# Last layer of a four-layer conditioned sequence kernel: two pairs of strips per batch in place of four units, with redrawn instruction orders

## Chip, cores and metric

One Trainium2 chip, all 8 cores. Each core has 4 of the 32 batches and all of the weights, and the cores don't talk to one another. The metric is device time in microseconds of the slowest core. Everything is float32.

## The reference, cut to what matters

Four layers run one after the other on x of 32 x 128 x 128, with a condition vector per batch: a DiT block with 16 heads of 64 (L0), a FiLM block with one head (L1), a DiT block with 16 heads of 8 (L2), and a graph attention layer (L3), which the change is about. Cut to its core:

```python
def _gat_attention(self_feat, cond_adj, label_bias, Wq, bq, Wk, bk, Wout, bout):
    kv = self_feat[:, :20]
    qh = (self_feat @ Wq.T + bq).reshape(B, N, 16, 8)
    kh = (kv @ Wk.T + bk).reshape(B, 20, 16, 8)
    aff = jnp.einsum('bnhd,bmhd->bnhm', qh, kh) / np.sqrt(8)
    aff = jnp.where(cond_adj[:, :, None, :] > 0, aff, NEG) + label_bias[:, :, None, :]
    w = jax.nn.softmax(aff, axis=-1)
    out_t = jnp.einsum('bnhm,bmf->bnhf', w, kv)
    return jnp.einsum('bnhf,hgf->bnhg', out_t, Wout).reshape(B, N, F) + bout
# output = v + relu(self_feat + both directions' attention), adjacency and its transpose
```

## The kernel before, in words

A core works on its 4 batches as 4 groups of one batch. Each group goes through four streams of steps: front (L0 attention, letters A to D), mid (L0 MLP and L1, J to M), back (L2, S to V) and last (L3, letters b, c, d, f for batches 0, 1, 2, 3). Two more streams, s and e, prepare weights and edges. `ORDERS` holds one string of letters for each of PE, DVE, ACT and POOL: each letter lets that engine issue the next step of that stream, so the strings fix the order of the instructions of each engine. `BANK_OF` deals the 8 PSUM banks to the results in PE's order. Engines meet by semaphores: a full and a free count per bank, and a count per batch for each kind of SBUF result. An instruction that waits holds all that stand behind it on its engine.

L3 of one batch: PE sums and projects x3T (L933), DVE gates it with the condition (L1454) and writes the self features sT (L1460). PE makes queries and keys (L933, L1124), DVE scales them (L1344, L1468), POOL spreads keys and values over block-diagonal tiles kbd and kv (L752, L763). The 16 heads are 4 strips of 4 heads, a strip being 32 of the 128 partitions. One unit is one strip: 128 queries by 2 directions x 4 heads x 20 keys = 160 elements. For each unit
- PE writes scores to a bank (L1162),
- DVE multiplies them with keep (L1490, out of PSUM), adds nbias (L1493) and takes the negated maxima, 8 columns (L1495),
- POOL adds the maxima (L776), ACT takes the exponential in place (L910),
- DVE sums (L1474) and takes reciprocals (L1477), POOL multiplies with them (L772),
- PE transposes two 128 x 80 blocks (L1151), ACT copies them out, 80 x 256 (L905).

Then PE multiplies with the values' product vb (L1143), DVE adds bias, sT and x3T (L1501, L1504), PE turns the result (L927, q), ACT copies it (L913) and SP stores it. Units are numbered by the step k of `last`: in step k an engine handles unit k, k - 1, ... k - 4 depending on its place in that list, so the last layer has 9 steps u3 per batch, in a ring of 6 buffers `p3`.

Other lines that the text speaks of: L866 and L872 are exponentials and copies of L2's attention on ACT, L888 its copy rT, which waits for PE's product L1094; L837 is the gelu of all MLPs, L963 and L968 or L941 the up and down projections; L1262 writes mhT, the normalised and modulated input of an MLP; L1441 writes x3T. ACT must load a table when it changes between gelu and exponential. A matmul or a float32 product counts as two passes in the trace (x16 for 8 matmuls), a transpose as one.

## Time and profile before

| what | us |
|---|---|
| median of 3 runs | 180.57 (179.56 to 180.8) |
| the profiled execution, whole | 180.82 |
| its span, first to last instruction, slowest core (core 1) | 178.7 |
| spans of the 8 cores | 177.0 to 178.7 |
| mean granted TensorE clock of core 1 | 0.928 |
| busy: PE, weight loads, DVE, ACT, POOL | 161.2, 136.0, 134.4, 118.0, 70.7 |

The span is that of one core in one profiled execution, and the whole execution takes 2.1 us more. Busy times of different engines overlap. All positions in the rows are us from the span's start.

### The profile page before, as it was taken

The numbers are of one execution on the slowest core, as the hardware profiler recorded it, in microseconds if no ns is written. First come the engines' busy times: TensorE is split into PE (matmuls) and PEld (weight loads), VectorE is DVE, ScalarE is ACT, GpSimd is POOL, SyncE is SP. The second block draws the span as 40 slices with busy tenths as digits, with TensorE's granted clock in tenths as the row PEclk, the third lists the DMA queues.
The fourth block names the chain that finished last, engine by engine and source line by source line (L and its number), as shares of the span: only waits on it lengthen the run. The fifth ranks groups of instructions, "written<-read, shape, count | busy, mean of one in ns | idle before, by whom it ended". The sixth has DMA issues, their size and how long they took to land.

```text
span 178.7 us, 4402 instructions; the slowest of 8 cores (177.0 to 178.7 us)
## 1 busy us (share of the span) xinstructions
PE 161.2 (90%) x1435; PEld 136.0 (76%) x1435; DVE 134.4 (75%) x512; ACT 118.0 (66%) x454; POOL 70.7 (40%) x146
## 2 busy tenths in 40 slices
PE   4899999999999999999899988798998999684993
PEld 3789999998899988699777867585866888562561
DVE  1357773986798989878788876667997789899851
ACT  4004988876776798734379999639999993412642
POOL 1211397383752335523333222450521344445920
PEclk9999999996999999999999999999999999955555
DMA  3999887000000000000000000000000000000002
GB/s 57 263 289 257 233 236 252 11 0 0 4 2 4 0 2 5 0 4 0 0 0 4 2 0 5 0 0 4 0 2 4 0 5 0 0 0 0 0 4 59
DMA packets 5917, 7.63 MB, mean 43 GB/s; under 512 B 515, under 2 KB 4920, under 8 KB 5768
## 3 DMA queue, kind: packets, MB, share of 16 engines
q1 hardware_dynamic: 5896, 7.36, 14.9%
q8 instruction: 12, 0.20, 0.5%
q14 instruction: 9, 0.07, 0.1%
HBM read 7.09 MB, written 0.26 MB: 41 GB/s over the span
## 4 chain that ended last, share of the span: by engine, by line
PE 62%; DVE 14%; ACT 13%; POOL 3%; issue 3%; DMA 2%; SPq 1%; DVEq 0%; ACTq 0%
PE bank L949 9%; ACT space L866 7%; PE bank L993 5%; PE bank L985 5%; PE bank L1002 4%; PE bank L963 4%; PE bank L1019 4%; PE bank L1008 4%; PE bank L968 3%; PE bank L927 3%; PE bank L933 3%; PE bank L941 3%; PE bank L1151 3%; ACT space L872 3%; DMA x_res<-in_x 2%
## 5 line engine op out<-in xcount | busy, mean ns | idle before, releaser
L651 POOL TENSOR_TENSOR rstd<-veps,half 128x1 f32<-128x1 f32 x24 | 13.2, 548 | 40.2 <-DVE veps L1249 27.1
L702 POOL TENSOR_TENSOR space<-space,frinv 128x256 f32<-128x256 f32 x32 | 19.2, 612 | 17.9 <-DVE frinv L1289 17.6
L812 ACT ACTIVATE space<-bank,fnegmax 128x128 f32<-128x128 f32 x64 | 22.8, 376 | 3.9 <-DVE fnegmax L1284 3.7
L866 ACT ACTIVATE space<-bank,negmax 128x128 f32<-128x128 f32 x64 | 23.1, 404 | 0.0
L837 ACT ACTIVATE mhid<-bank,col 128x128 f32<-128x128 f32 x48 | 14.0, 370 | 8.8 <-PE bank L963 8.7
L949 PE MATMUL bank<-mhT,w_qkv 128*128 128x128 f32 x128 | 17.7, 288 | 0.0
L949 PEld LDWEIGHTS bank<-mhT,w_qkv 128*128 128x128 f32 x128 | 16.4, 203 | 0.3 <-issue 0.2
L866 ACT ACTIVATION_READ_ACCUMULATOR space<-bank,negmax 128x1 f32 x64 | 15.6, 244 | 0.0
L823 ACT ACTIVATE space<-bank 128x256 f32<-128x256 f32 x16 | 5.8, 387 | 14.6 <-PE bank L949 14.5
L963 PE MATMUL bank<-mhT,w_up 128*128 128x128 f32 x96 | 14.8, 286 | 0.5 <-issue 0.5
L818 ACT ACTIVATE space<-bank 128x256 f32<-128x256 f32 x32 | 11.0, 392 | 5.5 <-PE bank L1002 5.5
L1284 DVE TENSOR_REDUCE fnegmax<-bank 128x2 f32<-128x256 f32 x32 | 11.7, 416 | 3.2 <-PE bank L993 3.1
L963 PEld LDWEIGHTS bank<-mhT,w_up 128*128 128x128 f32 x96 | 12.4, 191 | 1.9 <-issue 1.3
L812 ACT ACTIVATION_READ_ACCUMULATOR space<-bank,fnegmax 128x1 f32 x64 | 13.8, 215 | 0.0
L905 ACT ACTIVATE space<-bank 80x256 f32<-80x256 f32 x16 | 5.8, 376 | 10.7 <-PE bank L1151 10.6
L1262 DVE TENSOR_SCALAR mhT<-bank,mod 128x128 f32<-128x128 f32 x24 | 9.8, 406 | 4.0 <-PE bank L927 3.6
L927 PE MATMUL bank<-ident,mz 128*128 128x128 f32 x36 | 10.6, 303 | 1.9 <-DVE mz L1255 1.1
L1002 PE MATMUL bank<-ident,space 128*128 128x128 f32 x64 | 11.7, 298 | 0.0
L1392 DVE TENSOR_REDUCE negmax<-bank 128x4 f32<-128x512 f32 x16 | 10.3, 683 | 1.0 <-PE bank L1076 1.0
L1151 PE MATMUL bank<-ident,space 128*80 128x128 f32 x32 | 8.0, 395 | 3.0 <-POOL space L772 3.0
L993 PE MATMUL bank<-space 64*128 64x128 f32 x128 | 10.5, 302 | 0.1
L776 POOL TENSOR_TENSOR space<-space,nmax 128x160 f32<-128x160 f32 x16 | 7.5, 475 | 7.4 <-DVE nmax L1495 7.4
(175 smaller groups left out, 433.3 us busy)
## 6 DMA issues: line engine op xcount, KB each, us to landing
w_qkv<-in_w_qkv SPq DMA_DIRECT2D x1, 1152.0 KB, 8.4
w_mod<-in_w_mod SPq DMA_DIRECT2D x1, 896.0 KB, 13.9
w_up<-in_w_up SPq DMA_DIRECT2D x1, 768.0 KB, 9.0
w_down<-in_w_down SPq DMA_DIRECT2D x1, 768.0 KB, 10.9
w_out<-in_L_cond_W_out SPq DMA_DIRECT2D x1, 512.0 KB, 11.8
w_l<-in_w_l SPq DMA_DIRECT2D x2, 256.0 KB, 8.8
w_raw<-in_w SPq DMA_DIRECT2D x1, 512.0 KB, 7.1
adj<-in_mask_BxSxSx_ik SPq DMA_DIRECT2D x1, 440.0 KB
```

The source lines that it names most:

```text
L651: pool.tensor_tensor(w[g].rstd[:, stat, 0:n], w[g].veps[:, stat, 0:n], half[:, 0:n], ALU.pow).then_inc(rstd_ready.of(g), 1)
L702: pool.tensor_tensor(p, p, wide(w[g].frinv[:, u, :], D), ALU.mult).then_inc(fnormed.of(g), 1)
L812: ins = act.activation(w[g].fprobs[:, u % NP, b, :], P.bank(("S", u))[:, tok(b)], ACT.Exp, bias=w[g].fnegmax[:, u, b:b + 1], accum_out=w[g ...
L837: act.activation(part.hid[:, c, 0:P.t], P.result(f"f{l}_{c}"), ACT.Gelu, bias=col[:, b1 + c:b1 + c + 1]).then_inc(P.free_sem(f"f{l}_{c}"), 1)
L866: ins = act.activation(w[g].probs[:, u % NP, i, :], P.bank(("A", u))[:, tok(i)], ACT.Exp, bias=w[g].negmax[:, u, i:i + 1], accum_out=w[g]. ...
L927: ins = pe.transpose(P.bank(result)[:, tok(b)], src[:, b, :] if len(src.shape) == 3 else src[:, tok(b)], ident[:, :])
L949: ins = pe.matmul(P.bank(result)[:, tok(j * P.n, P.n)], w_qkv[:, c * P.together + j, weights, :], w[P.g].fhT[:, 0:P.t], start=True, stop=True)
L963: pe.matmul(P.result(result), w_up[:, l, tok(c)], part.hT[:, 0:P.t], start=True, stop=True).then_inc(P.full_sem(result), 1)
L993: ins = pe.matmul(P.bank(("S", 2 * c + r))[:, tok(b)], w[g].fq[rows, c % 2, tok(b)], w[g].fk[rows, c % 2, tok(b)], start=True, stop=True)
L1002: ins = pe.transpose(P.bank(("T", u))[:, tok(b)], w[g].fprobs[:, u % NP, b, :], ident[:, :])
L1151: ins = pe.transpose(P.bank(("T3", u))[0:KS, tok(j)], w[g].p3[:, u % P3, j, :, :].rearrange("p i m -> p (i m)"), ident[:, :])
L1284: dve.tensor_reduce(w[g].fnegmax[:, u, :], P.bank(("S", u))[:, 0:TH].rearrange("p (b k) -> p b k", b=PAIR), AX.X, ALU.max, negate=True).th ...
```

## The change

The last layer's unit steps are 5 per batch instead of 9, each on two strips. Steps 0 and 1 make the scores of two strips each, two DVE products and two DVE sums of 160 elements, and then one maximum, one shift and one exponential over both strips, 320 elements. Steps 2 and 3 do one sum over 320 elements, one reciprocal of 16 columns, one product on POOL, four transposes into one bank and one copy of 80 x 512 on ACT. Step 4 multiplies with the values. `p3` holds all four strips of a batch and is no ring any more. Per batch, DVE has 14 instructions in these steps instead of 20, POOL 4 instead of 8, ACT 4 instead of 8; PE's are the same. With the step lists changed, all four strings of `ORDERS` and `BANK_OF` are new, for all layers, not only the last; of them two lines stand here.

```diff
-def end_steps(size):
-    pair = min(PAIR, size)
-    units = S4 * size // pair
+def end_steps():
     steps = [Step("sum3", 0, ["sum3"], ["sum3"]),
              Step("self3", 0, ["self3"], ["self3"]), Step("qk3", 0, ["q3_0", "q3_1", "k3"], ["q3_0", "q3_1", "k3"])]
-    for s in range(units + 5):
-        begins, ends = [], []
-        if s < size // pair:
-            begins.append(f"vb_{s}")
-            ends.append(f"vb_{s}")
-        if s >= S4 + 4 and s % S4 == 0:
-            begins.append(f"a3_{s // S4 - 2}")
-            ends.append(f"a3_{s // S4 - 2}")
-        if 0 <= s - 4 < units:
-            begins.append(("T3", s - 4))
-            ends.append(("T3", s - 4))
-        if s < units:
-            begins += [("S3", s), ("S3", s + 1)] if s % 2 == 0 else []
-            ends.append(("S3", s))
-        steps.append(Step("u3", s, begins, ends))
+    for k in range(5):
+        both = [("S3", 2 * k), ("S3", 2 * k + 1)] if k < 2 else [("T3", k - 2)] if k < 4 else ["a3"]
+        steps.append(Step("u3", k, (["vb"] if k == 0 else []) + both, (["vb"] if k == 0 else []) + both))
...
     "PE": (
-        "eAADeBADBBeACADCBDBDAADAsDDADDADAABCDADDABAADeACDCDBDDCABBAABDDCACDDABADCAAsDDABDAeDABADeDADCBCeeDDC"
...
+        "BBDADAABABDBADCDDAADABDDDADBCAADCBADseAeDAADCAADDCBDDAeADADAADeCDBBADACAADCBDBCsACDDADBDCBADBDDADDCA"
...
-            p3_size = P3 * 4 * HS * NK3
-            t.p3 = space[:, 0:NP, :].rearrange("p s k -> p (s k)")[:, 0:p3_size].rearrange("p (u j i m) -> p u j i m", u=P3, j=4, i=HS)
-            t.p3T = space[0:KS, NP:NP + S4, :]
+            t.p3 = space[:, 0:NP, :].rearrange("p s k -> p (s k)")[:, 0:S4 * 2 * KS].rearrange("p (u d i m) -> p u d i m", u=S4, d=2, i=HS)
+            t.p3T = space[0:KS, NP:NP + 2, :].rearrange("k p t -> k (p t)").rearrange("k (u d t) -> k u d t", u=S4, d=2)
...
-                        if 0 <= k - 3 < P.units:
-                            pool.wait_ge(*rinv3_ready.nth(g, k - 3))
-                            pu = unit(k - 3)
-                            pool.tensor_tensor(pu, pu, wide(w[g].rinv3[:, k - 3, 0:2 * P.pair * HS], NK3), ALU.mult).then_inc(normed3.of(g), 1)
...
+                    elif what == "u3" and k < 2:
+                        pool.wait_ge(*max3_ready.nth(g, k))
+                        pu = w[g].p3[:, 2 * k:2 * k + 2, :, :, :].rearrange("p u d i m -> p (u d i) m")
+                        pool.tensor_tensor(pu, pu, wide(w[g].nmax3[:, k, :], NK3), ALU.add).then_inc(shifted3.of(g), 1)
+                    elif what == "u3" and k < 4:
+                        pool.wait_ge(*rinv3_ready.nth(g, k - 2))
+                        pu = w[g].p3[:, 2 * k - 4:2 * k - 2, :, :, :].rearrange("p u d i m -> p (u d i) m")
+                        pool.tensor_tensor(pu, pu, wide(w[g].rinv3[:, k - 2, :], NK3), ALU.mult).then_inc(normed3.of(g), 1)
...
-                        if 0 <= k - 4 < P.units:
-                            act.wait_ge(*P.full(("T3", k - 4)))
-                            act.activation(w[g].p3T[0:KS, k % S4, 0:2 * P.pair * D], P.bank(("T3", k - 4))[0:KS, 0:2 * P.pair * D],
-                                           ACT.Copy).then_inc(P.free_sem(("T3", k - 4)), 1)
-                        if 0 <= k - 2 < P.units:
-                            act.wait_ge(*shifted3.nth(g, k - 2))
-                            pu = w[g].p3[:, (k - 2) % P3, 0:2 * P.pair, :, :]
+                        if k < 2:
+                            act.wait_ge(*shifted3.nth(g, k))
+                            pu = w[g].p3[:, 2 * k:2 * k + 2, :, :, :].rearrange("p u d i m -> p (u d i m)")
                             act.activation(pu, pu, ACT.Exp).then_inc(exp3_ready.of(g), 1)
+                        elif k < 4:
+                            act.wait_ge(*P.full(("T3", k - 2)))
+                            act.activation(w[g].p3T[:, 2 * (k - 2):2 * (k - 2) + 2, :, :].rearrange("k u d t -> k (u d t)"), P.bank(("T3", k - 2))[0:KS, :],
+                                           ACT.Copy).then_inc(P.free_sem(("T3", k - 2)), 1)
...
+                        if k < 2:
+                            banks_free(P, drained=[f"q3_{d}" for d in range(2)] if k == 0 else [], empty=[("S3", u) for u in (2 * k, 2 * k + 1)])
+                            for d in range(2):
+                                for u in (2 * k, 2 * k + 1):
+                                    ins = pe.matmul(P.bank(("S3", u))[:, d * KS:(d + 1) * KS], w[g].q3[strip(u), d, tok(0)],
+                                                    w[g].kbd[strip(u), 0, d, :, :].rearrange("p i m -> p (i m)"), start=True, stop=True)
+                                    if d == 1:
+                                        ins.then_inc(P.full_sem(("S3", u)), 1)
...
+                        elif k < 4:
+                            p = k - 2
+                            pe.wait_ge(*normed3.nth(g, p))
+                            pe.wait_ge(*P.empty(("T3", p)))
+                            for u in (2 * p, 2 * p + 1):
                                 for d in range(2):
-                                    for s in range(S4):
-                                        ins = pe.matmul(P.bank(f"a3_{h}")[strip(s), tok(b2)], w[g].vb3[:, P.pair * h + b2, d, strip(s)],
-                                                        w[g].p3T[0:KS, s, tok(2 * b2 + d)], start=(d == 0), stop=(d == 1))
-                            ins.then_inc(P.full_sem(f"a3_{h}"), 1)
-                        if 0 <= k - 4 < P.units:
-                            u = k - 4
-                            pe.wait_ge(*normed3.nth(g, u))
-                            pe.wait_ge(*P.empty(("T3", u)))
-                            for j in range(2 * P.pair):
-                                ins = pe.transpose(P.bank(("T3", u))[0:KS, tok(j)], w[g].p3[:, u % P3, j, :, :].rearrange("p i m -> p (i m)"),
-                                                   ident[:, :])
-                            ins.then_inc(P.full_sem(("T3", u)), 1)
-                        if k < P.units and k % 2 == 0:
-                            h = k // S4
-                            if k % S4 == 0:
-                                pe.wait_ge(*kbd_ready.nth(g, P.pair * (h + 1) - 1))
-                            banks_free(P, drained=[f"q3_{d}" for d in range(2)] if k == 0 else [], empty=[("S3", u) for u in (k, k + 1)])
-                            for j in range(2 * P.pair):
-                                b, d = P.pair * h + j // 2, j % 2
-                                for u in (k, k + 1):
-                                    ins = pe.matmul(P.bank(("S3", u))[:, j * KS:(j + 1) * KS], w[g].q3[strip(u), d, tok(b)],
-                                                    w[g].kbd[strip(u), b, d, :, :].rearrange("p i m -> p (i m)"), start=True, stop=True)
-                                    if j == 2 * P.pair - 1:
-                                        ins.then_inc(P.full_sem(("S3", u)), 1)
+                                    ins = pe.transpose(P.bank(("T3", p))[0:KS, tok(2 * (u - 2 * p) + d)], w[g].p3[:, u, d, :, :].rearrange("p i m -> p (i m)"),
+                                                       ident[:, :])
+                            ins.then_inc(P.full_sem(("T3", p)), 1)
+                        else:
+                            banks_free(P, drained=["vb", ("T3", 0), ("T3", 1)], empty=["a3"])
+                            for d in range(2):
+                                for s in range(S4):
+                                    ins = pe.matmul(P.bank("a3")[strip(s), tok(0)], w[g].vb3[:, 0, d, strip(s)], w[g].p3T[:, s, d, :],
+                                                    start=(d == 0), stop=(d == 1))
+                            ins.then_inc(P.full_sem("a3"), 1)
...
-                        if 0 <= k - 3 < P.units:
-                            u = k - 3
-                            dve.wait_ge(*exp3_ready.nth(g, u))
-                            dve.tensor_reduce(w[g].rsum3[:, u, 0:2 * P.pair * HS], w[g].p3[:, u % P3, 0:2 * P.pair, :, :].rearrange("p j i m -> p (j i) m"), AX.X,
...
+                        if k < 2:
+                            kp = keep[:, P.base, :, :].unsqueeze(2).to_broadcast([D, 2, HS, NK3])
+                            nb = nbias[:, P.base, :, :].unsqueeze(2).to_broadcast([D, 2, HS, NK3])
+                            for u in (2 * k, 2 * k + 1):
+                                dve.wait_ge(*P.full(("S3", u)))
+                                dve.tensor_tensor(w[g].p3[:, u, :, :, :], P.bank(("S3", u))[:, 0:2 * KS].rearrange("p (d i m) -> p d i m", d=2, i=HS), kp,
+                                                  ALU.mult).then_inc(P.free_sem(("S3", u)), 1)
+                            for u in (2 * k, 2 * k + 1):
+                                dve.wait_ge(*P.drained(("S3", u)))
+                                ins = dve.tensor_tensor(w[g].p3[:, u, :, :, :], w[g].p3[:, u, :, :, :], nb, ALU.add)
+                            ins.then_inc(biased3.of(g), 1)
+                            dve.wait_ge(*biased3.nth(g, k))
+                            dve.tensor_reduce(w[g].nmax3[:, k, :], w[g].p3[:, 2 * k:2 * k + 2, :, :, :].rearrange("p u d i m -> p (u d i) m"), AX.X, ALU.max,
+                                              negate=True).then_inc(max3_ready.of(g), 1)
+                        elif k < 4:
...
+                            pu = w[g].p3[:, 2 * k - 4:2 * k - 2, :, :, :].rearrange("p u d i m -> p (u d i) m")
+                            dve.tensor_reduce(w[g].rsum3[:, k - 2, :], pu, AX.X, ALU.add).then_inc(chain.of(g), 1)
```

PE, in the second softmax's approach (L2 of batches 0 to 3), before. w_up is an up projection, w_down a down projection, rinvw and vm belong to the attention whose result ACT's L888 copies:

```order
L963 MATMUL bank<-mhT,w_up 128x128 x4
L927 MATMUL bank<-ident,x 128x128
L927 MATMUL bank<-ident,mz 128x128
L941 MATMUL bank<-w_down,mhid 128x128 x4
L927 MATMUL bank<-ident,mz 128x128
L963 MATMUL bank<-mhT,w_up 128x128 x4
L933 MATMUL bank<-mhT,w_l 128x128 x2
L941 MATMUL bank<-w_l,mhT 128x128
L1091 MATMUL bank<-ident,rinvw 128x128
L1094 MATMUL bank<-space,vm 32x128 x16
L1076 MATMUL bank<-km,qk 128x256 x4
```

And in the changed kernel (L912 and L934 are there what L941 and L963 are before, L1065 is L1094):

```order
L898 MATMUL bank<-ident,x 128x128
L898 MATMUL bank<-ident,mz 128x128
L934 MATMUL bank<-mhT,w_up 128x128 x4
L1062 MATMUL bank<-ident,rinvw 128x128
L1065 MATMUL bank<-space,vm 32x128 x16
L898 MATMUL bank<-ident,mz 128x128
L912 MATMUL bank<-w_down,mhid 128x128 x4
L904 MATMUL bank<-mhT,w_l 128x128 x2
L912 MATMUL bank<-w_l,mhT 128x128
L934 MATMUL bank<-mhT,w_up 128x128 x4
L904 MATMUL bank<-mhT,w_l 128x128
L1047 MATMUL bank<-km,qk 128x256 x4
```

The attention product with vm moved from behind the last four up projections to before them and before the down projections.

DVE, from x3T to sT of batch 2 (numbers behind names are batches), before:

```order
L1441 SCALAR_TENSOR_TENSOR x3T<-bank,mod,qk 128x128
L1482 TENSOR_TENSOR vb_1<-bank,blk 80x256
L1490 TENSOR_TENSOR space<-bank,keep 128x160
L1493 TENSOR_TENSOR space<-space,nbias 128x160
L1495 TENSOR_REDUCE nmax_1<-space 128x8
L1454 TENSOR_SCALAR q_2<-bank,gcond 128x128
L1474 TENSOR_REDUCE rsum_3<-space 128x8
L1477 RECIPROCAL rinv_3<-rsum_3 128x8
L1490 TENSOR_TENSOR space<-bank,keep 128x160
L1493 TENSOR_TENSOR space<-space,nbias 128x160
L1495 TENSOR_REDUCE nmax_3<-space 128x8
L1460 SCALAR_TENSOR_TENSOR sT<-bank,col,q_2 128x128
```

And in the changed kernel:

```order
L1405 SCALAR_TENSOR_TENSOR x3T<-bank,mod,qk 128x128
L1458 TENSOR_REDUCE rsum_0<-space 128x16
L1460 RECIPROCAL rinv_0<-rsum_0 128x16
L1418 TENSOR_SCALAR q_2<-bank,gcond 128x128
L1458 TENSOR_REDUCE rsum_3<-space 128x16
L1460 RECIPROCAL rinv_3<-rsum_3 128x16
L1424 SCALAR_TENSOR_TENSOR sT<-bank,col,q_2 128x128
```

The mask product of batch 1 and the two units of batches 1 and 3 that stood here moved behind sT; two sums over 320 elements stand here now. Further on, from the scaled queries and keys of batch 2 to its last maximum, DVE has five units and five sums before, and three pairs and two sums in the changed kernel.

PE at the end, from the first transposes behind the last scores, before:

```order
L1151 MATMUL bank<-ident,space 80x128 x10
L1143 MATMUL bank<-space,vb_0 32x128 x8
L1151 MATMUL bank<-ident,space 80x128 x10
L1143 MATMUL bank<-space,vb_1 32x128 x8
L1151 MATMUL bank<-ident,space 80x128 x4
L1143 MATMUL bank<-space,vb_3 32x128 x8
L1143 MATMUL bank<-space,vb_2 32x128 x8
L927 MATMUL bank<-ident,q_0 128x128
```

And in the changed kernel:

```order
L1120 MATMUL bank<-ident,space 80x128 x4
L1127 MATMUL bank<-space,vb_0 32x128 x8
L1120 MATMUL bank<-ident,space 80x128 x4
L1127 MATMUL bank<-space,vb_3 32x128 x8
L1120 MATMUL bank<-ident,space 80x128 x12
L1127 MATMUL bank<-space,vb_1 32x128 x8
L1127 MATMUL bank<-space,vb_2 32x128 x8
L898 MATMUL bank<-ident,q_0 128x128
```

Two groups of four transposes, of batch 3, stand ahead of this piece now, between the scores of batch 2, and the products of batch 3 come before those of batch 1.

## Rows read from the trace of the kernel before

**Rows 1.** The page: busy time of all engines, granted TensorE clock in 40 slices
```profile
PE 161.2 (90%) x1435; PEld 136.0 (76%) x1435; DVE 134.4 (75%) x512; ACT 118.0 (66%) x454; POOL 70.7 (40%) x146
...
PEclk9999999996999999999999999999999999955555
```

**Rows 2.** The chain that ended last: start us, us, what
```profile
118.93 1.05 PE bank L1094 x32
...
120.00 0.28 ACT rT L888
120.28 1.03 ACT mhid L837 x4
...
170.72 1.01 PE bank L1143 x16
171.74 1.01 PE bank L1151 x4
...
174.60 1.29 PE bank L927 x4
...
176.19 0.17 ACTq L364
```

**Rows 3.** DVE in order of time: start us, us, instruction, idle before
```profile
147.97 0.40 DVE L1262 TENSOR_SCALAR mhT<-bank,mod 128x128 f32<-128x128 f32 x1
...
152.73 0.34 DVE L1441 SCALAR_TENSOR_TENSOR x3T<-bank,mod,qk 128x128 f32<-128x128 f32 x1
...
153.72 0.33 DVE L1490 TENSOR_TENSOR space<-bank,keep 128x160 f32<-128x160 f32 x1
154.07 0.33 DVE L1493 TENSOR_TENSOR space<-space,nbias 128x160 f32<-128x160 f32 x1
154.44 0.32 DVE L1495 TENSOR_REDUCE nmax<-space 128x8 f32<-128x160 f32 x1
154.67 0.34 DVE L1454 TENSOR_SCALAR q<-bank,gcond 128x128 f32<-128x128 f32 x1
154.93 0.31 DVE L1474 TENSOR_REDUCE rsum<-space 128x8 f32<-128x160 f32 x1
155.28 0.20 DVE L1477 RECIPROCAL rinv<-rsum 128x8 f32<-128x8 f32 x1
155.40 0.27 DVE L1490 TENSOR_TENSOR space<-bank,keep 128x160 f32<-128x160 f32 x1
...
156.46 0.34 DVE L1460 SCALAR_TENSOR_TENSOR sT<-bank,col,q 128x128 f32<-128x128 f32 x1
...
158.74 0.60 DVE L1344 TENSOR_SCALAR q<-bank,col 128x128 f32<-128x128 f32 x2
...
166.94 0.32 DVE L1495 TENSOR_REDUCE nmax<-space 128x8 f32<-128x160 f32 x1
```

**Rows 4.** Groups by line and shape: count, busy us, mean ns of one
```profile
L702 POOL TENSOR_TENSOR space<-space,frinv 128x256 f32<-128x256 f32 x32 | 19.2, 612 | 17.9 <-DVE frinv L1289 17.6
...
L1392 DVE TENSOR_REDUCE negmax<-bank 128x4 f32<-128x512 f32 x16 | 10.3, 683 | 1.0 <-PE bank L1076 1.0
...
L872 ACT ACTIVATE space<-bank 128x512 f32<-128x512 f32 x16 | 9.8, 634 | 0.0
...
L910 ACT ACTIVATE space<-space 128x160 f32<-128x160 f32 x16 | 5.2, 335 | 3.1 <-POOL space L776 3.0
...
L729 POOL TENSOR_TENSOR km<-qk,head 128x512 f32<-128x512 f32 x4 | 4.2, 1040 | 8.2 <-ACT qk L842 8.2
```

**Rows 5.** PE in order of time, around 155 us
```profile
154.26 0.67 PE L1162 MATMUL bank<-kbd,q 32*128 32x80 f32 x8
156.86 0.58 PE L933 MATMUL bank<-sT,w 128*128 128x128 f32 x1 [1.93 <-DVE sT L1460]
```

**Rows 6.** ACT in order of time, around 145.5 us
```profile
145.54 0.34 ACT L910 ACTIVATE space<-space 128x160 f32<-128x160 f32 x1
145.78 0.36 ACT L905 ACTIVATE space<-bank 80x256 f32<-80x256 f32 x1
```

136 lines of the change are left out of this document (49 added, 87 removed).

## The prediction, made before the changed kernel had run

> **What bounds the kernel now.** I read the page first, then the chain that ended last, then DVE and PE in order of time. The page shows PE busy for 90% of the span and no other engine above 75% [rows 1], which makes PE look like the limit everywhere. The line PEclk and the chain correct that. TensorE's granted clock is full until about 156 us and 0.5 after it [rows 1], that is 1.2 instead of 2.4 GHz. PE had nothing to do from the end of its work at 154.9 until 156.86, where it waited 1.93 us for DVE's sT [rows 5], and the clock is low from then on. In the chain the reader should see who hands over to whom: ACT in the stretch before 139 (its wait at 120 us for PE's L1094 is the door to that stretch), then, in the end phase, DVE and POOL, and last PE at half clock, where the products of L1143 and the transposes of L1151 stand one behind the other to 174.6 [rows 2]. The last output copy ends at 176.19 and the span ends 2.51 us later, with the store.
>
> So the last layer's end has two faults: DVE is crowded with short instructions on 160 elements, and because everything they release comes late, PE's work piles up behind them at half clock.
>
> **How the batches stand.** The last batch is number 2 (letter d). Its x3T is written at 152.73, its sT at 156.46, its queries are scaled at 158.74, and its last unit's maximum ends at 166.94 + 0.32 = 167.26 [rows 3]. From there to the span's end are 11.44 us. I take the change along these marks. Order of batches in the end phase is 0, 3, 1, 2 in both kernels.
>
> **Prices, narrow.** One unit is three dependent DVE instructions, product with keep, sum with nbias, maximum: from 153.72 to 154.67, 0.95 us. Sum and reciprocal are 0.35 + 0.12 = 0.47 us (154.93, 155.28, 155.40). In both, an instruction that waits for the one before it starts 0.35 to 0.37 us after it, one that doesn't starts 0.23 to 0.26 after it (154.44 to 154.67 to 154.93) [rows 3].
>
> **Prices, wide.** The trace has none of these forms, so each is bounded. The maximum or sum over 320: from 0.32 at 160 elements [rows 3] and 0.683 at 512 [rows 4] it is 0.32 + 160 x 0.00103 = 0.485; it can't be under 0.32 nor over 0.64 (two narrow ones). A reciprocal of 16 columns instead of 8 I put at 0.16 from start to start (0.12 to 0.24). The products and sums stay at 160 elements, two of each in a row: four starts of 0.26, 0.26, 0.26, 0.37, then the maximum with 0.395, 1.55 in all; these have 32 elements more than the 128 of the row at 154.67, so I take 1.6 (two narrow units, 1.9, is the upper end, 1.4 the lower). Sum and reciprocal: 0.515 + 0.16 = 0.675 (0.94 upper, 0.5 lower). A pair thus costs DVE 2.28 where two units cost 2.84. POOL: between 0.612 at 256 and 1.04 at 512 elements [rows 4], 0.72 for 320 (ends: these two). Exponential: 0.335 at 160, 0.634 at 512 [rows 4], so 0.47 (0.335 to 0.67). The copy of four transposes, 80 x 512, I take as L872's 0.634 [rows 4]. PE's work is unchanged: the same matmuls and transposes.
>
> The 0.26 for the second product needs no wait between the two. The Trainium skill, VectorE: DVE Perf Modes, The DRAIN you can't avoid, says that a semaphore after each of eight copies cost nothing against one at the end; read strictly, all four starts would be 0.36, a wide triple 1.85 instead of 1.6, and the sum below would lose about 0.9 us. The trace, with 0.23 to 0.26 against 0.35, speaks for the shorter value where nothing is waited for.
>
> **The change part by part.**
> A, x3T to sT of batch 2. Before, 3.73 us: the mask product of batch 1, two units of batches 1 and 3 and a sum stand between (the order shows them). Now two wide sum-and-reciprocals and the gate q_2 stand there: 0.24 + 0.675 + 0.26 + 0.675 = 1.85. Saved 1.86 us. Their inputs should be there: the exponentials of batch 3 follow the gelus that end before x3T. If not, the ends are 0 and 2.4.
> B, sT to the scaled queries: 2.28 us before, set by four PE matmuls at half clock. Now DVE has a mask product and a wide triple to do meanwhile, 0.26 + 0.3 + 1.6 = 2.2. No gain, no loss.
> C, scaled queries to the last maximum, 8.52 us before: five narrow units and five narrow sums, 5 x 0.95 + 5 x 0.47 = 7.10, the rest 1.42 is common. Now three wide triples and two wide sums, 4.8 + 1.35 = 6.15. Saved 0.95 (ends 0 and 1.8).
> D, from the last maximum on. POOL's shift ends 0.76 later, the exponential at 1.27, DVE is free of the two other sums at 1.35, the reciprocal is there at 2.1, the normalised pair at 2.87. But three groups of four transposes wait in a row on PE, the first from about 1.5: at 1.01 each [rows 2] they end at 4.55, two times L1143's 16 passes at 1.01 end at 6.6, output sums, turn and copy take the 1.59 between 174.60 and 176.19 [rows 2], the store 2.51: 10.7 against 11.44. Saved 0.75 (ends -0.6 and 2.3). POOL's wider steps hide behind PE here; at 1.04 each they would just not.
> E, ACT before 139 us. Of batch 0, two narrow exponentials stood ahead of the switch to the gelu table, now none do: 2 x 0.24 (start to start, 145.54 to 145.78) [rows 6] = 0.47 saved, in a stretch in which ACT never waits.
> F, DVE between batch 2's mhT and x3T (147.97 to 152.73 [rows 3]): three narrow units of batch 3 become two wide triples, 2.85 to 3.2: 0.35 lost.
> G, the redrawn orders. One place can be priced. At 120 us ACT waits for L1094, and the last four gelus, whose matmuls L963 were long done, stand behind that (120.28, 1.03 us) [rows 2]; the exponentials can't start before. Now PE does the 32 passes of that product before the four w_down and the last up-projection, as the order shows. Counted from the end of the L963 before, PE had 26 passes at 0.11 and L1094's 1.05 to do, then rT 0.28 and the gelus 1.03: 5.2 us. Now the gelus follow 24 passes and 1.05, and the last is done some 0.9 after its matmul, 4.6 us; where PE also waited for gelus before, more is gained, up to 1.5. But other chains feed this place, and hundreds of rows before it are drawn anew with nothing in the trace to price them. I take 0.5 of it, and for the whole term -1.5 to 3.0 as ends (gain positive).
>
> Sum: 1.86 + 0.95 + 0.75 + 0.47 - 0.35 + 0.5 = 4.18 us. The profiled execution took 180.82 us for a span of 178.7; 180.82 - 4.18 = 176.6. It lies 0.25 above the median of the three runs, 180.57, which is inside their spread, so I leave 176.6.
>
> **The rivals.**
> 1. Gain as summed, 176.6, chance 0.54.
> 2. TensorE's clock stays at 2.4 GHz at the end, because the work of batch 3 and 0 comes earlier and fills the gap. Against it: the wait for sT remains, only shorter, and so does the one for the keys after it. At full clock the 32 passes of L1094 took 1.05, where 16 of L1143 took 1.01 [rows 2], so the last steps halve: transposes of the last pair end at 3.4 after the last maximum, its copy at 4.1, its products at 4.6, the end at 8.5 instead of 10.7, 174.4 us. Chance 0.13.
> 3. The gain is taken by other waits. DVE's saved time is real, but x3T and sT of batch 2 hang on PE and ACT too: then A gives 0.5, C 0.5, D 0, and G nothing: 0.5 + 0.5 + 0.47 - 0.35 = 1.1, so 179.7; with half of that loss 178.2. Chance 0.22. The Trainium skill, Perfetto Trace Analysis, Optimizing Scalar/DVE Operations, names this side: where an engine isn't full but makes others idle, breaking instructions up lets work end sooner. By the rows the wide last pair costs the chain 0.9 more than a narrow last unit (exponential 0.13, sum 0.2, two POOL steps 0.27 each by the slope of L702 and L729), which D would lose if PE's heap were gone.
> 4. Slower. The new DVE order puts batch 0's first wide sum two instructions ahead of batch 2's mhT. That sum waits for an exponential which ACT now does only after the gelus and a table load, at 145.54 by the row of before [rows 6], while mhT is written at 147.97 [rows 3]. The slack is about 2 us. If ACT is later than that, mhT, the up-projection and all behind it are late by the excess, and PE stands idle ahead of the up-projection. With a gap there like the 1.93 us of 155 us [rows 5], its clock falls some 6 us earlier, and the 50 or so passes from there to sT cost 0.11 us more each, 5.5 us. It decides from the point at which excess and clock together pass the 4.2 us saved: with 1 us of excess, 180.82 - 4.2 + 5.5 + 1 = 183.1. Chance 0.11.
>
> **How the numbers follow.** A measurement of this kernel can tell about 1% from no change, 1.8 us: faster means below 178.8, slower above 182.4. Case 1 and 2 are faster, 0.67, and of case 3 0.10: 0.77. Same: the other 0.12 of case 3 and 0.02 of case 4, 0.14. Slower: 0.09. The range goes from 173.5, case 2 with a unit cost at its lower end, to 180.2, beyond case 3; left out are some 0.07 above the clock's case on the low side and 0.11 on the high side. Case 1 alone spans 174.8 to 178.4.
>
> **What would show it.** In the new trace: sT of batch 2 less than 2.3 us after its x3T (A); DVE triples with a maximum of 0.49 on 320 elements, 1.6 us from start to start (prices); three groups of transposes and two of products back to back on PE after the last maximum, and the clock at 0.5 there (D); about 10.7 us from the last maximum to the end; the gelus before the second softmax ending before 121.3 (G). Wrong would be: x3T of batch 2 later than 153.5, PE idle for over a microsecond before 150, or wide POOL steps near 1.04.

## The result, and the profile after

The changed kernel took 182.81 us (median; 180.53 for the kernel before beside it): ratio 1.0123, 95% interval 1.0088 to 1.0157. It is slower by 1.2%, where 2.2% faster was forecast; 182.8 lies outside the range. On a second chip the two stood at 183.02 and 184.00, a ratio of 0.9970 (0.9944 to 0.9996). In both places the expected gain is missing. The last layer took 3.56 us less between the two slowest cores, the sum that was forecast for it, but only 2.30 less in the mean of the eight cores. Ahead of 70 us more was lost: 6.81 us between the slowest cores, 3.89 in the mean.

The profiled execution took 182.81 us; its slowest core is core 4, span 181.1 us. From its page:

```profile
PE 163.7 (90%) x1435; PEld 138.6 (77%) x1435; DVE 133.3 (74%) x488; ACT 116.7 (64%) x438; POOL 68.0 (38%) x130
...
PEclk9999999996699978999999999999999999997569
```

DVE has 24 instructions fewer than in [rows 1], as the wider forms want it, and the clock's last fall comes later. The low place at the 10th slice stands in [rows 1] too; here it reaches into the 11th (41 to 50 us). New is a second one, at the 15th and 16th (63 to 72 us). Just ahead of it PE stands still:

```profile
65.60 0.33 PE L898 MATMUL bank<-ident,mz 128*128 128x128 f32 x1 [2.28 <-DVE mz L1221]
65.77 1.81 PE L939 MATMUL bank<-mhid,w_down 128*128 128x128 f32 x8
```

It waits 2.28 us for DVE's L1221, the normalization of x_res, and POOL shows why that is late (POOL in order of time, and the same stretch of the chain that ended last):

```profile
61.79 0.56 POOL L631 TENSOR_TENSOR rstd<-veps,half 128x1 f32<-128x1 f32 x1 [3.40 <-DVE veps L1213]
62.31 0.87 POOL L671 TENSOR_TENSOR adjw<-adjf,labels 80x352 f32<-80x352 f32 x1
63.13 2.34 POOL L656 MEMSET vm<- 128x640 f32 x4
```
```profile
62.48 3.08 DVE mz L1221
65.56 0.04 issue
65.60 0.33 PE bank L898
```

L1221 reads and writes SBUF, mostly takes 0.34 us elsewhere, and took 3.08 here: it ends 0.1 us after the last MEMSET of vm. All cores show it (2.5 to 3.1 us, PE idle 1.7 to 2.3). In the kernel before, the same four MEMSETs stood at 24.65, and DVE worked beside them on data from PSUM, unhindered (core 1, POOL and DVE):

```profile
24.65 2.34 POOL L676 MEMSET vm<- 128x640 f32 x4
```
```profile
24.28 2.08 DVE L1284 TENSOR_REDUCE fnegmax<-bank 128x2 f32<-128x256 f32 x6 [0.48 <-PE bank L993]
```

The diff doesn't touch the MEMSETs. The redrawn order of POOL moved the step that issues them (letter s in ORDERS) behind the first MLP norms.

To see where the rest went, five of ACT's table loads serve as marks, called 1st to 5th here, since both kernels pass them in the same order (a load at 0.80, two between the 3rd and the 4th and those after the 5th are left out, and so is all that stands between). Core 1 of before and core 4 of after:

```profile
17.19 1.28 ACT L812 ACT_TABLE_LOAD   x1
57.44 1.28 ACT L837 ACT_TABLE_LOAD   x1
62.90 1.28 ACT L812 ACT_TABLE_LOAD   x1
110.48 1.28 ACT L837 ACT_TABLE_LOAD   x1
121.34 1.28 ACT L866 ACT_TABLE_LOAD   x1
```
```profile
19.30 1.28 ACT L783 ACT_TABLE_LOAD   x1
61.03 1.28 ACT L808 ACT_TABLE_LOAD   x1
69.71 1.28 ACT L783 ACT_TABLE_LOAD   x1
117.43 1.28 ACT L808 ACT_TABLE_LOAD   x1
127.01 1.28 ACT L837 ACT_TABLE_LOAD   x1
```

With x3T of batch 2 (152.73 [rows 3]; 158.69 after) and the span's end the account closes. The last column is the same difference taken between the means of the eight cores:

| stretch | before, core 1 | after, core 4 | difference | difference of the means |
|---|---|---|---|---|
| start to 1st load | 17.19 | 19.30 | +2.11 | +1.34 |
| 1st to 2nd | 40.25 | 41.73 | +1.48 | +0.16 |
| 2nd to 3rd | 5.46 | 8.68 | +3.22 | +2.39 |
| 3rd to 4th | 47.58 | 47.72 | +0.14 | +0.07 |
| 4th to 5th (second softmax) | 10.86 | 9.58 | -1.28 | -1.28 |
| 5th to x3T of batch 2 | 31.39 | 31.68 | +0.29 | +0.29 |
| x3T of batch 2 to the end | 25.97 | 22.41 | -3.56 | -2.30 |
| sum | 178.7 | 181.1 | +2.4 | +0.7 |

The last row shows why one core isn't enough. Core 1 of before is an exception: the other seven took 24.3 to 24.6 us there, because on them the clock came back to 2.4 GHz at 171 to 173 us, while on core 1 it stayed at 1.2 GHz. Cores 0 and 1 of before (columns: stretch, PE busy, clock, DMA):

```profile
170.00:178.00 8.00, 4.72 (x62) 0.89 0.12 35
```
```profile
170.00:178.00 8.00, 5.88 (x60) 0.50 0.12 35
```

The changed kernel takes 22.1 to 22.5 us there on all eight cores. So the last layer saved 2.2 us or so on a core like the seven, and 3.56 only against core 1.

The second and third rows of the table hold half clock besides the MEMSETs. The granted clock in two stretches, core 1 of before, cores 3 and 4 of after (columns: stretch, PE busy, clock, DMA):

```profile
40.00:60.00 20.00, 20.00 (x193) 0.91 0.01 2
60.00:75.00 15.00, 14.93 (x146) 1.00 0.01 2
```
```profile
40.00:60.00 20.00, 19.91 (x192) 0.91 0.01 2
60.00:75.00 15.00, 12.67 (x118) 1.00 0.01 2
```
```profile
40.00:60.00 20.00, 19.91 (x178) 0.83 0.01 2
60.00:75.00 15.00, 12.72 (x100) 0.89 0.00 1
```

0.91 over 20 us is 3.6 us at 1.2 GHz, 0.83 is 6.8, and 0.89 over 15 us is 3.3. Core 3 lacks the longer stretch and the second one, and its span is 177.2, less than before's 178.7. Four of the eight cores (0, 1, 4, 5) have both, behind PE's 2.3 us of idle time, and the slowest core sets the time. The kernel before had the longer first stretch on cores 0 and 4 only, and no second one. So the table's second row is 1.48 us on the slowest core and 0.16 in the mean: which cores have the longer half clock differs from run to run, and core 2 of after has none there.

### The profile page after: what moved, and what is told of

Read it like the earlier page. It is cut to its first block, busy times and chain, and to the rows that moved or that the text cites. A ratio compares the mean times of both kernels' runs of the same rounds, so it can differ in the third digit from the quotient of the medians.

```text
span 181.1 us, 4337 instructions; the slowest of 8 cores (173.6 to 181.1 us)
## 1 busy us (share of the span) xinstructions
PE 163.7 (90%) x1435; PEld 138.6 (77%) x1435; DVE 133.3 (74%) x488; ACT 116.7 (64%) x438; POOL 68.0 (38%) x130
## 4 chain that ended last, share of the span: by engine, by line
PE 57%; ACT 16%; DVE 15%; issue 3%; DMA 3%; POOL 3%; SPq 1%; DVEq 0%; POOLq 0%
ACT space L837 10%; PE bank L920 10%; PE bank L964 6%; PE bank L979 5%; PE bank L973 4%; PE bank L956 4%; PE bank L934 3%; PE bank L990 3%; PE bank L1120 3%; DVE mz L1221 3%; DMA x_res<-in_x 3%; PE bank L904 3%; PE bank L898 3%; ACT space L843 3%; PE bank L939 3%
## 5 line engine op out<-in xcount | busy, mean ns | idle before, releaser
L920 PE MATMUL bank<-mhT,w_qkv 128*128 128x128 f32 x128 | 19.1, 302 | 0.0
L920 PEld LDWEIGHTS bank<-mhT,w_qkv 128*128 128x128 f32 x128 | 17.5, 215 | 0.6 <-issue 0.5
L934 PE MATMUL bank<-mhT,w_up 128*128 128x128 f32 x96 | 15.7, 297 | 0.7 <-DVE mhT L1226 0.7
L1248 DVE TENSOR_REDUCE fnegmax<-bank 128x2 f32<-128x256 f32 x32 | 13.4, 528 | 2.6 <-PE bank L964 2.1
L934 PEld LDWEIGHTS bank<-mhT,w_up 128*128 128x128 f32 x96 | 13.1, 203 | 2.2 <-DVE mhT L1226 1.1
L964 PE MATMUL bank<-space 64*128 64x128 f32 x128 | 11.5, 318 | 0.0
L973 PE MATMUL bank<-ident,space 128*128 128x128 f32 x64 | 10.8, 288 | 0.0
L964 PEld LDWEIGHTS bank<-space 64*128 64x128 f32 x128 | 9.3, 213 | 1.9 <-issue 1.7
L898 PEld LDWEIGHTS bank<-ident,mz 128*128 128x128 f32 x36 | 5.2, 147 | 6.9 <-DVE mz L1221 4.7
L939 PE MATMUL bank<-mhid,w_down 128*128 128x128 f32 x64 | 9.9, 294 | 0.1
## 6 DMA issues: line engine op xcount, KB each, us to landing
w_down<-in_w_down SPq DMA_DIRECT2D x1, 768.0 KB, 10.1
```

What stands on the lines that cost most here:

```text
L898: ins = pe.transpose(P.bank(result)[:, tok(b)], src[:, b, :] if len(src.shape) == 3 else src[:, tok(b)], ident[:, :])
L920: ins = pe.matmul(P.bank(result)[:, tok(j * P.n, P.n)], w_qkv[:, c * P.together + j, weights, :], w[P.g].fhT[:, 0:P.t], start=True, stop=True)
L934: pe.matmul(P.result(result), w_up[:, l, tok(c)], part.hT[:, 0:P.t], start=True, stop=True).then_inc(P.full_sem(result), 1)
L939: ins = pe.matmul(P.result(f"g{l}"), w_down[:, l, c, :], part.hid[:, c, 0:P.t], start=(c == 0), stop=(c == FF - 1))
L964: ins = pe.matmul(P.bank(("S", 2 * c + r))[:, tok(b)], w[g].fq[rows, c % 2, tok(b)], w[g].fk[rows, c % 2, tok(b)], start=True, stop=True)
L973: ins = pe.transpose(P.bank(("T", u))[:, tok(b)], w[g].fprobs[:, u % NP, b, :], ident[:, :])
```

## The experiments

Ratios hold within one group, to the kernel before on the same chip; that kernel took 180.5 us on the first chip and 182.2 to 184.0 on the later ones, so the groups aren't compared in microseconds. Where the expectations place half clock at 27 or 31 us after the start, they mean the first stretch, which stands between 37 and 53 us in all profiles here.

**First group: the MEMSETs and the redraw.** a_early_memset takes the MEMSETs out of the step and puts them at POOL's head:

```
             pool.wait_ge(half_ready, 1)
+            for g in range(NG):
+                pool.memset(w[g].vm[:, :, :, :], 0.0).then_inc(vm_zeroed, 1)
...
                     elif what == "w3" and k == 0:
-                        for g in range(NG):
-                            pool.memset(w[g].vm[:, :, :, :], 0.0).then_inc(vm_zeroed, 1)
```

> The changed kernel with one edit: POOL's four MEMSETs of vm stand at the head of its program instead of behind the first normalizations. Theory (the shared port): in the changed kernel's trace these MEMSETs (2.3 us each group, at 58 to 63 us) hold up DVE's normalization of x_res, which takes 3.06 us instead of 0.34, and PE stands idle 2.3 us behind it; without that the DVE instruction is back at 0.34, the idle time of PE at the turn L898 is gone, and the second stretch of half clock that follows it on four of the cores goes with it. Time 182.8 less 2.3 to 4.4: 178.4 to 180.5. Rival (the redrawn orders lose it elsewhere, in the stretch up to 66 us): the instruction is short but time stays at 182 to 183. Rival (the MEMSET is as much in the way at the head): 182.8 or more, with a late first table load.

Measured: 179.44 us, ratio 0.9859 (0.9810 to 0.9909). The first theory held in the main: no PE gap, no second stretch of half clock on any core, and the second to third load 4.97 us instead of 6.7 to 8.7. The first stretch stood on four cores only in this profile, which the edit doesn't explain. L1221 (L1220 here) isn't back at 0.34 but takes 0.78 on all cores, and ends 0.1 us after adjw, another POOL instruction (core 4, DVE and POOL):

```profile
60.67 0.78 DVE L1220 TENSOR_SCALAR mz<-x_res,mv,rstd 128x128 f32<-128x128 f32 x1
```
```profile
60.49 0.87 POOL L670 TENSOR_TENSOR adjw<-adjf,labels 80x352 f32<-80x352 f32 x1
```

b_late_memset does the opposite in the kernel before:

```
                     if what == "stat":
                         rsqrt(MID[g].stat, g, k)
+                        if k == 1 and g == LATE:
+                            for h in range(NG):
+                                pool.memset(w[h].vm[:, :, :, :], 0.0).then_inc(vm_zeroed, 1)
```

> The kernel before with one edit: POOL's four MEMSETs of vm moved from about 25 us to right behind the rsqrt of the second MLP of one group (about 60 us), as in the changed kernel. Theory (the shared port): a DVE instruction from SBUF to SBUF beside them takes 2.5 to 3 us, PE waits 2 us or more; 180.5 plus 2.3 (gap alone) to 4.4 (gap and a stretch of half clock behind it): 182.8 to 184.9. Rival (the MEMSETs are harmless where they stand, and the redrawn orders lose the time otherwise): 180.5 within 1 per cent.

Measured: 184.27 us, ratio 1.0124 (1.0072 to 1.0175), 2.1 us more. The normalization takes 2.33 us and PE waits 1.67 (core 0, and the same on all cores), a little less than forecast; no second stretch of half clock followed this gap.

```profile
61.39 2.33 DVE L1258 TENSOR_SCALAR mz<-x_res,mv,rstd 128x128 f32<-128x128 f32 x1
```
```profile
63.78 0.33 PE L928 MATMUL bank<-ident,mz 128*128 128x128 f32 x1 [1.67 <-DVE mz L1258]
```

g_old_first and h_old_most keep the old orders and banks for PE's first 230 and 324 steps (and the same steps of the other engines), then take the changed ones.

> The changed kernel, but with the orders and banks of the kernel before for the first 230 steps of PE (and the same steps on the other engines, the MEMSETs among them); from there the changed orders. About the first 90 us are then the kernel before. Theory (all the loss lies ahead of 66 us; the last layer's new form and the redraw behind it gain): 180.5 less 1.3 (table load to second softmax, 10.86 against 9.57 us) less 3.6 (x3T of batch 2 to the end): about 175.6, 174.5 to 177. Rival (the second half gains only because the first half is late, as buffers and banks are free by then): 178 to 181.

> As the one before, but the orders of the kernel before are kept for PE's first 324 steps, up to the first strips of the last layer; only the last layer and what stands beside it is new. Theory: 180.5 less the 3.6 us of the last batch alone, 176.9, 176 to 178; the difference to the kernel that keeps 230 steps is the 1.3 us ahead of the second softmax. Rival (the last layer's wider form itself gains nothing, the redraw does): 179.5 to 181.

Measured: 183.05 us, ratio 1.0040 (1.0007 to 1.0073), and 184.58, 1.0138 (1.0092 to 1.0185). Both theories missed, by a cost of the experiment: two orders don't fit at a seam. In g the stretch from 92 us to the 4th load takes 20.6 us instead of 17.8 (core 5), in h the one behind the 5th load 22 instead of 18. Behind the seam both have the short end, 22.1 and 22.4 us from x3T of batch 2. They say nothing on the first half.

**Second group: the last layer alone, and the mods matmuls.** c_old_orders keeps the old orders whole; of the nine u3 letters of a batch five stay (PE's steps 0, 2, 6, 7, 8; DVE's 0, 2, 4, 6, 8; ACT's 3, 5, 6, 7, 8; POOL's 2, 4, 5, 6, 8).

> The last layer's new form alone: the orders and banks of the kernel before are kept whole, and the last layer's nine steps per batch become five, each put where one of the nine stood. There is no seam between two orders, as there was in the kernels that kept the first 230 and 324 steps and lost 3 and 4 us where the orders met. Theory (the new form gains at the end of the kernel, the redraw is a separate matter): from x3T of batch 2 to the end some 3.5 us less than before (25.97 us there, 22.1 to 22.5 in all kernels with the new form so far), nothing elsewhere: ratio to before about 0.98, 0.975 to 0.987. Rival (with the old orders the merged steps of batches 0, 1 and 3 get in the way of the other batches, so that only the redraw makes the form pay): ratio 0.99 to 1.01, with the time from the table load at 121 us to x3T of batch 2 longer than 31.4 us.

Measured: ratio 0.9916 (0.9854 to 0.9978), from a median of 181.92 us (182.50 over all 13 executions). That lies in the rival's range, and the rival's mark is there: from the 5th load to x3T 32.4 us instead of 31.4. From x3T to the end it took 23.5 us in the mean of the cores (23.8 on core 4), against 24.6 before and 22.3 in the changed kernel. So of the 2.30 us that the mean gained at the end, the wider form gives 1.2 and the order around it 1.1, and the form alone pays 1.0 of its share back ahead of x3T. What is left of it is small, 0.8% by the ratio.

d_spread (on a_early_memset) and e_before_spread (on the kernel before) cut the mods matmuls in pieces:

```
                     elif what == "turn":
                         pe.wait_ge(*z_ready.nth(g, 0))
                         turn(P, "ln0", w[g].fz)
+                    if waiting and what in ("S", "T'", "a"):
+                        some_mods(5)
```

> The changed kernel with the early MEMSETs and one more edit: PE's 28 four-column matmuls of mods are no longer in one piece (3.3 us at 38 to 42 us) but five at a time ahead of later steps. Theory (the piece of narrow matmuls brings on the stretch of half clock that follows it, 3.4 us on some cores and 6.8 on others, since the granted clock falls behind it on nearly every core): the stretch is gone, 1.7 to 3.4 us less than the kernel with early MEMSETs alone (ratio 0.986), so a ratio of 0.967 to 0.976. Rival (the clock falls for another reason): the half clock at 27 us after the record's start stays, ratio 0.98 to 0.99.

> The kernel before with the same spreading of the mods matmuls alone. Theory: the stretch of half clock at about 46 us is gone, 1.7 us less on the cores that had 3.4 us of it, 3.4 on the others: ratio 0.98 to 0.99. Rival: the stretch stays, ratio 0.995 to 1.01.

Measured: 180.83 us, 0.9890 (0.9828 to 0.9952), and 186.42, 1.0185 (1.0117 to 1.0254). The theory as put fell: the stretch of half clock stayed in d on all eight cores and grew in e, to 10 us on six of them (core 0):

```profile
40.00:60.00 20.00, 19.14 (x158) 0.74 0.01 1
```

That still left two readings: the matmuls aren't the cause, or they are and stay it when spread out.

**Third group: the dose.** j_double_memset issues the four MEMSETs twice in the late place, with a wait between; k_one_late leaves one of the four there and puts three at the head.

```
                         for g in range(NG):
                             pool.memset(w[g].vm[:, :, :, :], 0.0).then_inc(vm_zeroed, 1)
+                        pool.wait_ge(vm_zeroed, NG)
+                        for g in range(NG):
+                            pool.memset(w[g].vm[:, :, :, :], 0.0).then_inc(vm_zeroed, 1)
```

> The changed kernel with the vm MEMSETs doubled where it has them (behind the first normalizations): four, then the same four again, 2 x 2.34 us of POOL. Theory (DVE's SBUF to SBUF instruction is held for as long as the MEMSETs run): L1221 mz<-x_res,mv,rstd there takes about 5.4 us instead of 3.06, or two of them 3 us each if DVE gets in between the two groups of four; PE stands idle some 2.3 us longer than in the changed kernel, 4.6 us in all; the ratio to before is 1.012 plus 0.013 for the gap: 1.022 to 1.04, the upper end if the clock falls for longer behind it. Rival (DVE waits once for some other reason, such as POOL's late rstd): the DVE instruction stays at about 3 us and the ratio at 1.01 to 1.018.

> The changed kernel with three of the four vm MEMSETs at the head of POOL's program and only the last one (0.58 us) where the changed kernel has all four. Theory: L1221 there takes at most 0.34 + 0.6, about 0.9 us, PE's gap ahead of L898 is 0 to 0.6 us, no second stretch of half clock: ratio to before 0.984 to 0.992 (0.986 with none late). Rival (any MEMSET there costs a fixed wait): the DVE instruction near 3 us and a ratio of 1.00 to 1.012.

Measured: j 183.40 us, 0.9967 (0.9938 to 0.9997); k 179.81, 0.9768 (0.9705 to 0.9831). k was faster than expected. Its normalization takes 1.35 us on all cores, and PE waits 0.56 for it. With 0, 1 and 4 MEMSETs behind adjw the instruction took 0.78, 1.35 and 3.06 us: 0.57 for each MEMSET, which is what one lasts (2.34 / 4 = 0.585). In j it stays at 3.06: 0.06 us lie between the two groups of MEMSETs, DVE gets in there, and the second group meets only work that nobody waits for (core 1, POOL and DVE).

```profile
62.95 2.34 POOL L656 MEMSET vm<- 128x640 f32 x4
65.35 2.35 POOL L659 MEMSET vm<- 128x640 f32 x4
```
```profile
62.31 3.06 DVE L1224 TENSOR_SCALAR mz<-x_res,mv,rstd 128x128 f32<-128x128 f32 x1
```

So the ratio of 1.022 or more that the first theory gave for j was wrong, but not because a fixed wait was at work, as k shows. And j, with the changed kernel's gap, stood at 0.997 where the changed kernel had stood at 1.012, which called for the next group.

**Fourth group, one chip.** p_after_again is the changed kernel, q_early_again is a_early_memset. m_wide_mods (on q) and n_before_wide (on the kernel before) give the mods matmuls 128 columns instead of 4:

```
-ins = pe.matmul(P.bank("mods")[:, m * B:(m + 1) * B], w_mod[:, m, :], condT[:, 0 if m < 6 else 1, :],
+rhs = condT[:, 0 if m < 6 else 1, :].unsqueeze(1).to_broadcast([D, 32, B])
+ins = pe.matmul(P.bank("mods")[:, m * B:m * B + 32 * B].rearrange("p (r b) -> p r b", b=B), w_mod[:, m, :], rhs,
```

> The changed kernel once more, on one chip with the next three, since the kernel with doubled MEMSETs, whose stretches are as long as the changed kernel's, gave a ratio of 0.997 on another chip. Theory (MEMSETs 2.3 us direct, the rest by stretches of half clock that differ by chip): ratio 0.995 to 1.012. Rival (the 1.012 of the first measurement holds everywhere, and doubling the MEMSETs helped for a reason not yet seen): 1.009 to 1.016.

> The changed kernel with all MEMSETs at the head, again, beside the unchanged one on the same chip: the difference of the two is what the MEMSETs cost. Theory: 2.3 us direct and up to 1.7 of half clock behind the gap, so 0.013 to 0.022 of the ratio below p. Rival (their cost was the chip's): within 0.006 of p.

> Early MEMSETs, and the 14 mods matmuls take 128 columns instead of 4 (the four columns of condT repeated 32 times by a stride of zero; each result lands in a window of the bank whose first four columns stay). At 0.11 us for a pass of 128 columns elsewhere and 0.12 for these with 4, they take as long as before. Theory (the stretch of half clock behind them comes from what TensorE did in them): no stretch at 27 or 31 us after the start on any core, 1.7 to 3.4 us less than q, a ratio of 0.965 to 0.977. Rival (it comes from something else, such as the end of the loads): the stretch stays as in q, same ratio as q.

> The kernel before with the wide mods matmuls alone. Theory: no stretch of half clock at 27 us, 1.7 us less on most cores and 3.4 on two: ratio 0.98 to 0.99. Rival: stretch and ratio unchanged, 0.995 to 1.005.

Measured, beside 184.00 us of before: p 183.02, 0.9970 (0.9944 to 0.9996); q 179.90, 0.9789 (0.9755 to 0.9823); m 177.62, 0.9665 (0.9640 to 0.9690); n 181.42, 0.9872 (0.9848 to 0.9895). The late MEMSETs cost 3.1 us here, as expected. The wide mods matmuls bring 2.3 us in the one kernel and 2.6 in the other. They take no longer (28 passes in 3.4 us, in n 4.0, against 3.3 to 3.5), and the half clock between 40 and 60 us is gone on all eight cores of both (in n, clock at 0.81 reaches into that window, to 46 us on four cores). PE's group of these matmuls on core 3 of before, and of m:

```profile
L1178 PE MATMUL bank<-condT,w_mod 128*128 128x4 f32 x28 | 3.3, 254 | 0.0
```
```profile
L1142 PE MATMUL bank<-condT,w_mod 128*128 128x128 f32 x28 | 3.4, 276 | 0.0
```

And the stretch on core 0 of m:

```profile
40.00:60.00 20.00, 19.84 (x204) 1.00 0.01 2
```

So the stretch hangs on how these matmuls are built. In the twelve profiles that have them narrow and in one piece it stands on 81 of 96 cores; in the four that have them wide, on none of 32. It begins between 2.2 us before their end and 1.4 us behind it, with no idle time of PE ahead. Why some cores pass the narrow ones without it is open.

**Fifth group: filling PE's last waits.** s_filled lets PE multiply ident by ident where it would wait for batch 2 (6 passes ahead of x3T, 12 ahead of the keys), t_wide_again is m again.

```
                         if k == 0:
+                            if g == 2:
+                                pe.wait_ge(*P.empty("vb"))
+                                for _ in range(6):
+                                    pe.matmul(P.bank("vb")[:, tok(0)], ident[:, :], ident[:, :], start=True, stop=True)
```

> The kernel with early MEMSETs and wide mods matmuls, and in the last layer of batch 2 PE multiplies ident by ident into the bank it is about to use while it would wait: 6 passes ahead of x3T, 12 ahead of the keys' weights (0.7 and 1.3 us). Theory (the idle time there makes the clock fall at about 161 us, as the prediction's second rival had it): the last stretch runs at full clock or falls later, PE's heap behind the last maximum shrinks and DVE's sums set the end; 1 to 2.2 us less than t, ratio 0.006 to 0.012 below it. Rival (the clock falls all the same, since the last layer's passes on 32 rows and 80 columns are not enough work, or the filling only stands in the way): same as t within 0.003, or up to 0.005 above.

> The same kernel without the filling, on the same chip. Both theories: ratio 0.964 to 0.975 by what the chip was worth in the runs so far, no stretch of half clock at 27 or 31 us after the start.

Measured: s 178.04 us, 0.9690 (0.9657 to 0.9722), t 177.74, 0.9679 (0.9643 to 0.9716): the same. The clock did answer: counted from x3T its last fall comes 3 to 13 us later, and the mean granted clock is 0.95 to 0.99 by core, against 0.94 to 0.96. On core 3, where it fell latest, the way from x3T to the end takes 21.1 us against 22.3 in t; there PE now waits for POOL's normalised pairs instead. On core 2, the slowest, it takes 22.5. So the time is the same, as the rival had it, and the filling did move the clock's fall, as the theory had it.

**Last: the kernel before on a later chip.**

> The kernel before, unchanged, for its profile on a later chip. Theory (its stretch of half clock in the first third is longer there than the 3.4 us that most cores had in the first profile, and a stretch at 0.81 stands ahead of it): most cores with 6.8 us or more at half clock around 27 us after the start, table load at 57 to 58 us now at 59 to 60, time 182 to 184. Rival (the early stretches are as in the first profile and the loss is somewhere else, such as the loads or the end): 3.4 us on most cores and the same 57 to 58 us.

Measured: 183.04 us. Cores 0 to 3 are as in the first profile (177.8 to 178.4 us). Cores 4 to 7 run some 19 us at a granted clock of 0.81 from about 18 us on, and need 179.7 to 180.9; their half clock behind it is no longer than on the others (3.4 us). So of the first theory the stretch at 0.81 is right and the longer half clock is not. The changed kernels have stretches at 0.81 on the later chips too (6 to 15 us) and none in the first profile. Why the ratio of the changed kernel moved from 1.012 to 0.997 between chips thus stays open; the early stretches differ, and no run held them fixed.

## Why the prediction was wrong

**What failed is term G**, "the redrawn orders", +0.5 us with ends of -1.5 to 3.0. One place was priced and all others were put at nothing. The priced one was sized too small: from the 4th to the 5th load 1.28 us were gained. But the redraw moved POOL's MEMSETs beside a DVE instruction on which PE waits, 2.25 us directly (7.22 us from 2nd to 3rd load on core 3, 4.97 in a_early_memset), and half clock behind PE's gap adds 1.46 on four cores (8.68 against 7.22); without the MEMSETs the new order is 0.49 faster there than the old one with its 5.46. The early stretch was 1.48 longer on the slowest core than in before's profile, and 0.16 in the mean. And the first load came later, 18.6 us in the mean of the cores against 17.3; the load's own place in the order changed, so how much of this is loss was not isolated. Without A to D the table has 5.96 us lost (2.97 in the means), where E, F and G together had 0.62 won; even G's lower end of -1.5 lies above both. The order of POOL showed the move; no term of the prediction looked at what stood beside it. It also read the clock as full until 156 us, though the tenth slice of [rows 1] stands at 0.6, and so the stretch that the wide mods matmuls remove had no place in it.

**The last layer, A to D**, was forecast at 3.56 us and gave 3.56 between core 1 of before and core 4 (25.97 to 22.41). That the two agree is luck: the parts came out otherwise, and term D starts from the 11.44 us of core 1, the one core whose clock stayed at half to the end. The rows of core 4:

```profile
158.69 0.34 DVE L1405 SCALAR_TENSOR_TENSOR x3T<-bank,mod,qk 128x128 f32<-128x128 f32 x1
...
160.86 0.26 DVE L1424 SCALAR_TENSOR_TENSOR sT<-bank,col,q 128x128 f32<-128x128 f32 x1
...
162.99 0.60 DVE L1308 TENSOR_SCALAR q<-bank,col 128x128 f32<-128x128 f32 x2
...
163.80 0.47 DVE L1458 TENSOR_REDUCE rsum<-space 128x16 f32<-128x320 f32 x1
164.30 0.25 DVE L1460 RECIPROCAL rinv<-rsum 128x16 f32<-128x16 f32 x1
164.47 0.49 DVE L1446 TENSOR_TENSOR space<-bank,keep 128x160 f32<-128x160 f32 x2
...
167.14 0.56 DVE L1446 TENSOR_TENSOR space<-bank,keep 128x160 f32<-128x160 f32 x2 [0.64 <-PE bank L1110]
...
170.63 0.49 DVE L1453 TENSOR_REDUCE nmax<-space 128x16 f32<-128x320 f32 x1
```

A: 2.17 us (1.85 forecast, 3.73 before), saved 1.56 instead of 1.86. B: 2.13, saved 0.15 instead of 0. C: 162.99 to 171.12, 8.13 us, saved 0.39 (0.6 at most on other cores) instead of 0.95: DVE waits 0.64 for PE's scores at half clock, and again beside POOL's long steps, where two sums take 0.90 instead of 0.55. D: from 171.12 to the end 9.98, which is 1.46 less than core 1's 11.44, where 0.75 was forecast; but the seven other cores of before took 9.8 to 10.1 there, and the eight of after take 9.8 to 10.1, so on these D saved nothing. PE's heap is done 6.0 us after the last maximum instead of the forecast 6.6, since its last 16 passes are back at full clock, 0.68 instead of 1.01 (the chain):

```profile
173.23 1.87 PE bank L1120 x8
175.10 0.02 issue
175.12 1.11 ACT space L880 x2
176.24 0.25 issue
176.48 0.68 PE bank L1127 x16
```

The prices held: maximum over 320 elements 0.49 (0.485), a free-running triple 1.46 (1.6), sum and reciprocal 0.67 (0.675), POOL's wide steps 0.73 and 0.69 (0.72). The second product follows after 0.24, as assumed, and not after 0.36.

**E** gave nothing (18.05 us from the 5th to the 6th load against 18.01) instead of 0.47; **F** lost nothing (4.70 from mhT to x3T against 4.76) instead of 0.35. **Of the rivals**, the fourth named the outcome, a PE gap with the clock falling behind it, 183.1 us, but its place and cause were wrong: batch 0's sum didn't hold up mhT (sum 153.31, mhT 153.99, no wait). The second, full clock at the end, didn't come; s_filled suggests that its price was too high (1.2 us gained on the one core with 19 us of full clock behind x3T, where 2.2 were put), since POOL takes over. The third, gains swallowed at the end, was close for C (0.5; measured 0.39 to 0.6) and for D (0; off core 1 nothing), but A gave 1.56 on every core where it put 0.5.

The Trainium skill, SBUF — State Buffer, Who interferes with whom, says that DVE and GpSimd share one pair of ports as an exclusive lock, that a tensor_scalar in a two-port mode takes it, that the other engine is blocked for the whole instruction, and that a tensor_reduce never contends on trn2. The traces agree in that a tensor_scalar from SBUF to SBUF is held while POOL works and six reductions from PSUM at 24.28 are not. They go further in one point: the hold didn't end with one POOL instruction, but went on over adjw and all four MEMSETs, 0.57 us for each MEMSET. Which mode L1221 ran in, no trace shows.

## What to carry to other kernels

When an order is redrawn, list the long instructions of POOL that moved and look up what DVE does beside each in the new place; 2.3 us of zeroing are free beside reductions from PSUM and cost PE 2.3 us beside a normalization. Price the last stage by its rows, as here, but read it on several cores first, as the slowest one can be an exception (25.97 us against 24.3 to 24.6); and give no expected gain to "everything else was redrawn": the slowest of eight cores collects every gap and every clock fall behind it. The kernel to keep is the changed one with the MEMSETs at the head and the wide mods matmuls: 177.62 us beside 184.00, and 177.74 beside 184.02 on another chip.
